# First stage without GpSimd: cosine and sine phases on shared rows, C times D formed once and spread by transfers, both terms added by TensorE

## The chip, the cores and the metric

The kernel runs on one core of one Trainium2 chip, as one launch. The metric is device time in microseconds, the median of several runs. Engines are named as in the profile: PE is TensorE, DVE is VectorE, ACT is ScalarE, POOL is GpSimd, SP is SyncE, which issues most transfers (DMA). The five run side by side, each its own list of instructions in order, and wait for one another on semaphores.

## What is computed

The program is a small tower: a state-space mixing stage, an attention-like stage, a mixture of experts, a second (lightning) attention and a feed-forward layer with rounded weights. The change lies in the first:

```python
dt = exp(log_dt)                                  # (H,)   H = 256
Cc = C[..., 0] + 1j * C[..., 1]                   # (8, H, N)  N = 64
w  = -exp(log_w_real) + 1j * w_imag               # (H, N)
dtA = w * dt[:, None]
Cm = Cc * (exp(dtA) - 1.0) / w
K  = einsum('chn,hnl->chl', Cm, exp(dtA[:, :, None] * arange(512)))
out = 2 * K.real                                  # (8, 256, 512)
```

What follows (two attention stages, experts, feed-forward) takes this output and is the same in both kernels.

## The kernel before

`s4_stage` computes the formula in float32. The 64 values of n stand on partitions, twice: the upper half of the 128 partitions holds the same n again, so that one contraction over 128 partitions adds the product of real parts and that of imaginary parts. A position l = 64 a + 8 i + j is split in three digits of eight, so that exp(dtA l) is a product of three complex factors. Their tables are `tab[:, 0]` to `tab[:, 5]`, two for each digit (`STEP = (64, 8, 1)`), each 128 x 256 x 8.

**Prologue.** DVE loads its parameters, computes exponentials by a polynomial (L132 to L142), the decay exponent `are` and the reduced phase `fr` (L145 to L150). POOL multiplies `fr` by eight steps into `u` (L231), once for each digit. DVE brings each of six phases into range (`wrap`, L158 and L159), ACT takes its sine (L264) and DVE multiplies it by the decay (`damp`, L165), which ACT has computed with 24 exponentials (L258). Between, DVE forms D = (exp(dtA) - 1) / w in real and imaginary part (L173 to L194), and POOL six products and sums of C with D into `C1` and `C2` (L238 to L240).

**Loop.** Eight turns of two half turns, w = 0 and 1, each for 16 of the 256 features. DVE forms the positions' factor E in three instructions: two products (L214, L215) and a sum (L217). POOL forms G1 and G2, C1 and C2 times the tables of the first digit (L248). DVE adds G2 to G1 for the second eight features (L219), so that PE there needs one product; for the first eight PE takes two, G1 and G2, and adds them in PSUM (L289). ACT evicts PSUM in four instructions into `hT` (L273). E, G and PSUM have two buffers, one for each w. DVE and POOL wait, before they write buffer w again, until PE has read it (`s_mm[w]`); PE waits until ACT has evicted it (`s_ev[w]`).

SP loads parameters, constants and C (L118 to L120), and then clears the routed rows of the later mixture stage in HBM from the tile `zero` (L122), and waits for that. A barrier of all engines ends the stage (L294). The next stage's loads and its first LayerNorm come behind it.

Of the kernel before, what the change touches and what calls it, by code (L numbers as in the profile page):

```python
# [6 lines left out]
F32 = mybir.dt.float32  # L7
# [30 lines left out]
TWO_PI = 2.0 * np.pi * (1.0 - 2.0 ** -22)  # L38

# [18 lines left out]
def s4_stage(nc, hT, prm, xri, cst, rows_d):  # L58
# [9 lines left out]
    PEH = GH // 2  # L68
    STEP = (64, 8, 1)
    N_FR = 25  # L70
    with ExitStack() as ctx:
# [38 lines left out]
        s_u, s_D, s_E, s_G, s_Gs = (sem(f"s4_{n}") for n in ("u_ready", "D_ready", "E_ready", "G_terms_ready", "G_terms_summed"))  # L110
        s_mm = [sem(f"s4_sums_ready{w}") for w in range(2)]
        s_ev = [sem(f"s4_sums_read{w}") for w in range(2)]
        OFF, RAD = 24, 32
        block = ctx.enter_context(nc.Block())

        @block.sync
        def _(sp):
            sp.dma_start(par[:], prm).then_inc(s_par, 16)  # L118
            sp.dma_start(cs[:], cst).then_inc(s_par, 16)
            sp.dma_start(C[:], xri).then_inc(s_x, 16)  # L120
            sp.wait_ge(s_zero, 1)
            sp.dma_start(rows_d.rearrange("(p r) f -> p r f", p=P), zero[:].unsqueeze(1).to_broadcast([P, NTL * ST // P, 2 * D])).then_inc(s_fill, 16)  # L122
            sp.wait_ge(s_fill, 16)

        @block.vector
        def _(dve):
            v = nc.vector
            st = Steps(dve, s_dve)
            dve.wait_ge(s_par, 32)

            y = par[:, 0:2, :]
            st.link(v.tensor_scalar(k[:], y, float(1 / np.log(2.0)), MAGIC, ALU.mult, ALU.add))  # L132
            st.link(v.tensor_scalar(k[:], k[:], MAGIC, 127.0, ALU.subtract, ALU.min))
            st.link(v.tensor_scalar(k[:], k[:], -126.0, None, ALU.max))
            st.link(v.scalar_tensor_tensor(out=r[:], in0=k[:], scalar=-0.693145751953125, in1=y, op0=ALU.mult, op1=ALU.add))
            st.link(v.scalar_tensor_tensor(out=r[:], in0=k[:], scalar=-1.4286068203094172e-06, in1=r[:], op0=ALU.mult, op1=ALU.add))
            st.link(v.tensor_scalar(kb[:], k[:], 127.0, float(2 ** 23), ALU.add, ALU.mult))
            st.link(v.tensor_scalar(pol[:], r[:], 1 / 5040.0, 1 / 720.0, ALU.mult, ALU.add))
            for c in (1 / 120.0, 1 / 24.0, 1 / 6.0, 0.5, 1.0, 1.0):
                st.link(v.tensor_tensor(pol[:], pol[:], r[:], ALU.mult))  # L140
                st.link(v.tensor_scalar(pol[:], pol[:], c, None, ALU.add))
            st.link(v.tensor_tensor(ex[:], pol[:], kb[:].bitcast(F32), ALU.mult))  # L142
            dt, ea, wi = ex[:, 0, :], ex[:, 1, :], par[:, 2, :]

            st.link(v.scalar_tensor_tensor(out=are[:], in0=ea, scalar=-1.0, in1=dt, op0=ALU.mult, op1=ALU.mult))  # L145
            st.link(v.tensor_tensor(fr[:], wi, dt, ALU.mult))
            st.link(v.tensor_scalar(fr[:], fr[:], float(1 / (2 * np.pi)), None, ALU.mult))
            st.link(v.tensor_scalar(t0[:], fr[:], MAGIC, MAGIC, ALU.add, ALU.subtract))
            st.n += 1
            v.tensor_tensor(fr[:], fr[:], t0[:], ALU.subtract).then_inc(s_dve, 1)  # L150
            dve.wait_ge(s_dve, st.n)
            assert st.n == N_FR

            def wrap(n, w):

                q = 2 * n + w
                dve.wait_ge(s_u, n + 1)
                st.link(v.tensor_scalar(kk[:, w], u[:, n % 2], cs[:, OFF + q:OFF + q + 1], MAGIC, ALU.add, ALU.add))  # L158
                v.scalar_tensor_tensor(out=kk[:, w], in0=kk[:, w], scalar=MAGIC, in1=u[:, n % 2], op0=ALU.subtract, op1=ALU.subtract).then_inc(s_ph, 1)  # L159

            def damp(n, w):
                q = 2 * n + w
                dve.wait_ge(s_dec, n + 1)
                dve.wait_ge(s_wave, q + 1)
                v.tensor_tensor(tab[:, q], kk[:, w], tab[:, 2 * n + 1], ALU.mult).then_inc(s_tab, 1)  # L165
                dve.wait_ge(s_tab, q + 1)
# [15 lines left out]
            L(v.tensor_tensor(t0[:], ea, ea, ALU.mult))  # L182
            L(v.tensor_tensor(t3[:], wi, wi, ALU.mult))
            L(v.tensor_tensor(t0[:], t0[:], t3[:], ALU.add))
            L(v.tensor_scalar(t0[:], t0[:], 0.5, None, ALU.mult))
            L(v.reciprocal(t0[:], t0[:]))
            L(v.tensor_tensor(Dr[:], t2[:], wi, ALU.mult))
            L(v.tensor_tensor(t3[:], t1[:], ea, ALU.mult))
            L(v.tensor_tensor(Dr[:], Dr[:], t3[:], ALU.subtract))
            L(v.tensor_tensor(Dr[:], Dr[:], t0[:], ALU.mult))  # L190
# [31 lines left out]
        @block.gpsimd  # L222
        def _(pool):
            g = nc.gpsimd
            g.memset(zero[:], 0.0).then_inc(s_zero, 1)
            pool.wait_ge(s_dve, N_FR)
            for n in range(3):
                if n == 2:
                    pool.wait_ge(s_ph, 2)
                m = cs[:, 8 * n:8 * n + 8].unsqueeze(1).to_broadcast([P, CH, 8])  # L230
                g.tensor_tensor(u[:, n % 2], fr[:].unsqueeze(2).to_broadcast([P, CH, 8]), m, ALU.mult).then_inc(s_u, 1)  # L231

            pool.wait_ge(s_D, 1)
            pool.wait_ge(s_x, 16)
            st = Steps(pool, s_pool)
            Db = [d[:].unsqueeze(1).to_broadcast([P, B, CH]) for d in (Dr, Di)]
            for Cx, second, op in ((C1, 0, ALU.subtract), (C2, 1, ALU.add)):
                st.link(g.tensor_tensor(Cx[:], C[:, 0], Db[second], ALU.mult))  # L238
                st.link(g.tensor_tensor(Cw[:], C[:, 1], Db[1 - second], ALU.mult))
                st.link(g.tensor_tensor(Cx[:], Cx[:], Cw[:], op))  # L240
            pool.wait_ge(s_tab, 2)
            full = [P, GH, B, 8]
            with pool.Fori(0, NIT // 2) as it:
                for w in range(2):
                    hs = bass.ds(it * (2 * GH) + w * GH, GH)
                    pool.wait_ge(s_mm[w], it)
                    for Gx, Cx, Px in ((G1, C1, tab[:, 0]), (G2, C2, tab[:, 1])):
                        g.tensor_tensor(Gx[:, w], Cx[:, :, hs].rearrange("p c h -> p h c").unsqueeze(3).to_broadcast(full),  # L248
                                        Px[:, hs, :].unsqueeze(2).to_broadcast(full), ALU.mult).then_inc(s_G, 1)

        @block.scalar
        def _(act):
            a = nc.scalar
            act.wait_ge(s_dve, N_FR)
            a.activation(th[:], are[:], ACT.Tanh, scale=0.5).then_inc(s_small, 1)
            for n in range(3):
                for j in range(8):
                    ins = a.activation(tab[:, 2 * n + 1, :, j], are[:], ACT.Exp, scale=float(STEP[n] * j))  # L258
                ins.then_inc(s_dec, 1)
# [1601 lines left out]
```

## Time and profile before

| | us |
|---|---|
| median of 3 runs | 1607.96 |
| lowest, highest run | 1607.75, 1610.36 |
| profiled execution | 1609.36 |
| its span | 1607.60 |
| mean granted clock of PE, share of full speed | 0.902 |

| engine | busy us | share of the span |
|---|---|---|
| PE | 1208.3 | 75% |
| DVE | 972.7 | 61% |
| ACT | 671.9 | 42% |
| POOL | 302.8 | 19% |

The span is the time between the first and the last instruction of the profiled execution; 1.76 us lie around it. Busy shares are means over stages with different limits, so the rows below are read by stretch. A row of the timeline gives the start, the time to the end of the group, the engine, the line and operation, what is written and read, and how many instructions were merged. A matmul on float32 stands in the trace as two instructions.

### The profile page before, as it was taken

What the parts mean: (1) busy time and instruction counts of PE and PEld (TensorE: products, weight loads), DVE (VectorE), ACT (ScalarE), POOL (GpSimd) and SP (SyncE); (2) the same over time, 40 slices, a digit from 0 to 9 for tenths busy, and PEclk for the clock granted to TensorE, in tenths of its full rate; (3) what the DMA queues carried; (4) which work ended last, traced back from release to release, by engine and by line L of the source; (5) the groups of instructions that cost most, each with busy time, mean ns of one, the idle gap of its engine ahead of it and who ended that gap; (6) DMA issues with size and microseconds to landing.
All of it is one profiled execution on the core that took longest, in us unless ns stands there. A gap on an engine that the chain in (4) does not pass through costs nothing. (4 is left out here: it accounts for less than half of the span.)

```text
span 1607.6 us, 19467 instructions
## 1 busy us (share of the span) xinstructions
PE 1208.3 (75%) x7165; PEld 683.5 (43%) x7187; DVE 972.7 (61%) x1317; ACT 671.9 (42%) x1162; POOL 302.8 (19%) x173
## 2 busy tenths in 40 slices
PE   0013337999953999999999999421999999977998
PEld 0013323444422444447777777211444444433443
DVE  7999962565446322237777777474262625267997
ACT  4022323777741422126666665144323232315554
POOL 3866742133121222000000000440000000000000
PEclk9996557999975999999999999755999999998999
DMA  9000022424240511114666675442210101010001
GB/s 359 4 0 0 0 82 101 189 87 189 105 170 11 197 63 64 53 69 171 249 254 256 253 266 191 131 118 92 118 53 0 52 1 51 12 29 7 32 26 40
DMA packets 38270, 166.62 MB, mean 104 GB/s; under 512 B 4160, under 2 KB 4544, under 8 KB 33728
## 3 DMA queue, kind: packets, MB, share of 16 engines
q1 hardware_dynamic: 29776, 136.96, 23.0%
q0 software_dynamic: 8432, 28.84, 5.2%
q8 instruction: 38, 0.62, 0.2%
q14 instruction: 24, 0.20, 0.0%
HBM read 129.08 MB, written 36.70 MB: 103 GB/s over the span
## 5 line engine op out<-in xcount | busy, mean ns | idle before, releaser
L289 PE MATMUL s_ps<-s_G,s_E 128*64 128x64 f32 x768 | 44.1, 301 | 183.6 <-DVE s_E L217 179.3
L573 PE MATMUL at_ps<-xn,at_W 128*128 (+1 forms) x384 | 176.1, 618 | 7.9 <-DVE xn L412 7.9
L989 PE MATMUL mo_ps<-xn,mo_shared_weights 128*128 128x512 f16 x576 | 130.6, 384 | 7.9 <-DVE mo_shared_weights L1182 7.9
L573 PEld LDWEIGHTS at_ps<-xn,at_W 128*128 128x128 f32 x384 | 75.9, 199 | 105.2 <-issue 105.2
L289 PEld LDWEIGHTS s_ps<-s_G,s_E 128*64 128x64 f32 x768 | 40.5, 207 | 187.1 <-issue 181.7
L248 POOL TENSOR_TENSOR s_G<-s_C,s_tab 128x1024 f32 x32 | 95.7, 3021 | 42.0 <-PE s_ps L289 41.6
L989 PE MATMUL mo_ps<-mo_tile_x,mo_tile_weights 128*128 128x256 f16 (+1 forms) x864 | 98.0, 275 | 2.2 <-DVE mo_tile_x L1214 2.2
L989 PEld LDWEIGHTS mo_ps<-mo_tile_x,mo_tile_weights 128*128 128x128 f16 (+1 forms) x864 | 88.7, 107 | 12.3 <-issue 2.3
L989 PE MATMUL mo_ps<-mo_tile_x,mo_shared_weights 128*128 128x256 f16 (+1 forms) x792 | 89.9, 276 | 2.0 <-DVE mo_tile_x L1214 2.0
L1459 PE MATMUL li_pj<-hT,li_W 128*128 x384 | 85.5, 385 | 6.2 <-DVE li_W L1400 6.2
L989 PEld LDWEIGHTS mo_ps<-xn,mo_shared_weights 128*128 128x128 f16 x576 | 56.2, 99 | 73.7 <-DVE mo_shared_weights L1182 8.0
L989 PEld LDWEIGHTS mo_ps<-mo_tile_x,mo_shared_weights 128*128 128x128 f16 (+1 forms) x792 | 81.4, 107 | 11.3 <-ACT mo_tile_x L1136 2.2
L1201 DVE SCALAR_TENSOR_TENSOR mo_hf<-mo_ps,mo_hidden_scale,mo_si 128x512 f32<-128x512 f32 x24 | 18.0, 750 | 107.8 <-PE mo_ps L989 107.8
L972 POOL DMA_DIRECT2D mo_ys<-mo_rows x23 | 16.5, 717 | 352.3 <-DVE mo_rows L1221 352.3
L1418 DVE SCALAR_TENSOR_TENSOR li_vt<-li_pj,li_product_scales,li_bv 128x512 f32<-128x512 f32 x16 | 12.0, 751 | 106.7 <-PE li_pj L1467 85.5
L660 DVE CUSTOM_DVE_ANT_0 at_junk<-at_qkv 128x256 f32<-128x256 f32 x32 | 24.2, 793 | 84.7 <-ACT at_qkv L592 84.7
L273 ACT ACTIVATE hT<-s_ps 64x256 f32 x64 | 38.7, 605 | 87.7 <-PE s_ps L289 87.1
L1187 DVE SCALAR_TENSOR_TENSOR mo_tile_weights<-mo_raw,mo_weight_scales,mo_tile_weights 128x1408 f16<-128x1408 f32 (+1 forms) x36 | 62.3, 1729 | 21.3 <-ACT mo_tile_weights L1110 21.3
L1478 PE MATMUL li_sc<-li_work,li_qk 128*128 128x512 f32 x128 | 62.5, 611 | 11.6 <-DVE li_work L1425 7.2
L1370 ACT ACTIVATE li_work<-li_qk 32x256 f32<-32x256 f32 x128 | 52.9, 413 | 41.7 <-PE li_sc L1480 40.0
L1187 DVE SCALAR_TENSOR_TENSOR mo_shared_weights<-mo_raw,mo_weight_scales,mo_shared_weights 128x1408 f16<-128x1408 f32 (+1 forms) x33 | 57.1, 1729 | 20.2 <-ACT mo_shared_weights L1110 20.2
L1361 ACT ACTIVATE li_qk<-li_pj,li_bqk,li_product_scales 128x512 f32<-128x512 f32 x32 | 24.9, 777 | 104.4 <-PE li_pj L1459 104.4
(311 smaller groups left out, 2538.1 us busy)
## 6 DMA issues: line engine op xcount, KB each, us to landing
mo_raw<-in_mo_we SPq DMA_DIRECT2D x23, 2176.0 KB, 8.5
at_moe_weights<-in_mo_wn SPq DMA_DIRECT2D x12, 1536.0 KB, 8.7
mo_xs<-s_zero SPq DMA_DIRECT2D x1, 11776.0 KB, 39.4
mo_tile_rows<-mo_xs SPq DMA_DIRECT2D x23, 512.0 KB, 9.2
mo_ys<-mo_rows POOLq DMA_DIRECT2D x23, 512.0 KB, 3.2
at_ffn_weights<-in_ff_w SPq DMA_DIRECT2D x8, 1024.0 KB, 4.9
li_ffn_weights<-in_ff_w SPq DMA_DIRECT2D x16, 512.0 KB, 3.6
mo_raw<-in_mo_ws SPq DMA_DIRECT2D x3, 1536.0 KB, 6.5
```

The source lines that it names most:

```text
L248: g.tensor_tensor(Gx[:, w], Cx[:, :, hs].rearrange("p c h -> p h c").unsqueeze(3).to_broadcast(full), Px[:, hs, :].unsqueeze(2).to_broadca ...
L273: ins = a.activation(dst, ps[64 * ch:64 * ch + 64, w, :, :, :, odd], ACT.Copy)
L289: mm = nc.tensor.matmul(ps[half:half + 64, w, h // 2], Et[:, w, h, :], Gx[:, w, h], start=(n == 0), stop=(n == len(terms) - 1), skip_group ...
L573: mm = nc.tensor.matmul(ps[:, p, m], W[:, kc, m * D + fc * P:m * D + fc * P + P], xn[:, bass.ds(t, 1), kc].squeeze(1), start=(kc == 0), st ...
L660: ins = v.tensor_tensor_reduce(junk2[:, p, b * S:b * S + S], qkv[:, p, 1, b * S:b * S + S], qkv[:, p, 2, b * S:b * S + S], 1.0, 0.0, ALU.m ...
L989: mm = nc.tensor.matmul(dst, w[a], x[b], start=(first and i == 0), stop=(last and i == 2))
L1187: v.scalar_tensor_tensor(out=wcut(wt[j % 2][:, 1], k), in0=wcut(raw[:, (j + 1) % 2], k), scalar=ws[:, k:k + 1], in1=wcut(wt[j % 2][:, 0], ...
L1201: v.scalar_tensor_tensor(out=hf[:, k % 2], in0=u_ps, scalar=kup[:, 0:1], in1=si[:, k % 2], op0=ALU.mult, op1=ALU.mult).then_inc(s_hf, 1)
L1361: a.activation(qk[:, i % 2, i // 2], pj[:, p], ACT.Identity, scale=dq[:, i % 2:i % 2 + 1], bias=bqk[:, i % 2, i // 2:i // 2 + 1]).then_inc ...
L1370: ins = a.activation(qz[r, g % 2, j], qk[r, 0, fc, b * S:b * S + S], ACT.Copy)
L1459: mm = nc.tensor.matmul(dst, W[:, m, a, kc, fc * P:fc * P + P], x[b][:, kc], start=(kc + n == 0), stop=(kc == QD - 1 and n == 2))
L1478: nc.tensor.matmul(sc[:, LO[j]], qk[:, 1, fc, b * S:b * S + P], qz[:, g % 2, 2 * j:2 * j + 2], start=True, stop=True)
```

## The change

POOL keeps only the clearing of `zero`. What it did goes elsewhere:

- **Phases.** Cosine and sine of a digit differ by a quarter turn. Before, each of the six tables had a phase of its own on all 128 partitions. After, one phase row serves both: the lower 64 partitions hold the phase with a quarter added, the upper 64 the phase itself, so that there are three wraps in place of six. ACT takes sines of one half into either half (`wave`), with sign and quarter in scale and bias: ten instructions, eight of them on 64 partitions, in place of six on 128.
- **Products with the steps.** The first `u` is formed by DVE, the other two by 16 scaled copies on ACT.
- **C times D.** Formed once by three DVE instructions on 128 partitions: the lower half holds what goes to `C1`, the upper what goes to `C2`. Four transfers of 64 partitions copy each half to both halves of `C1` and `C2`. SP issues them, and the fill of the routed rows comes behind them. C times D and its second term lie in the room of `tab[:, 0]` and `tab[:, 1]`, so ACT's last three sines wait for the transfers.
- **Order.** The digits are worked in the order 1, 2, 0. ACT has its small sines first, then the copies, the exponentials and the sines; the functions alternate between two table sets more often. Decays have a tile of their own (`dec`). `u`, E and G share one room.
- **Loop.** DVE forms E as before and then both G products; its half-size sum is gone. PE takes two products for each of the 16 features.

The core of the diff; in the rest, tiles are cut from shared room and L is short for the linked issue that waits for its own result:

```diff
         @block.sync
             sp.dma_start(C[:], xri).then_inc(s_x, 16)
+            sp.wait_ge(s_CD, 1)
+            for Cx, half in ((C1, LO), (C2, HI)):
+                for to in (LO, HI):
+                    sp.dma_start(Cx[to], U[half]).then_inc(s_C, 16)
             sp.wait_ge(s_zero, 1)
             sp.dma_start(rows_d..., zero...).then_inc(s_fill, 16)
             sp.wait_ge(s_fill, 16)
         @block.vector
-            wrap(0, 0)
-            wrap(0, 1)
+            L(v.tensor_tensor(u[ORDER[0]], fr[:].unsqueeze(2).to_broadcast([P, CH, 8]), m, ALU.mult))
+            def wrap(i):
+                n = ORDER[i]
+                if i:
+                    dve.wait_ge(s_u, i)
+                    dve.wait_ge(s_ph, i)
+                L(v.tensor_scalar(kk, u[n], cs[:, OFF:OFF + 1], MAGIC, ALU.add, ALU.add))
+                v.scalar_tensor_tensor(out=u[n], in0=kk, scalar=MAGIC, in1=u[n], op0=ALU.subtract, op1=ALU.subtract).then_inc(s_ph, 1)
+            wrap(0)
+            L(v.tensor_tensor(t3[:], wi, wi, ALU.mult))
+            L(v.tensor_tensor(t2[:], ea, ea, ALU.mult))
+            L(v.tensor_tensor(t3[:], t2[:], t3[:], ALU.add))
+            L(v.tensor_scalar(t3[:], t3[:], 0.5, None, ALU.mult))
+            L(v.reciprocal(t3[:], t3[:]))
             dve.wait_ge(s_small, 3)
...
+            v.tensor_tensor(Dp[LO], t0[LO], t3[LO], ALU.mult)
+            v.scalar_tensor_tensor(out=Dp[HI], in0=t2[HI], scalar=-1.0, in1=t3[HI], op0=ALU.mult, op1=ALU.mult)
+            v.tensor_tensor(Dq[LO], t2[LO], t3[LO], ALU.mult)
+            L(v.tensor_tensor(Dq[HI], t0[HI], t3[HI], ALU.mult))
+            wrap(1)
+            dve.wait_ge(s_x, 16)
+            L(v.tensor_tensor(U, C[:, 0], Dp[:].unsqueeze(1).to_broadcast([P, B, CH]), ALU.mult))
+            L(v.tensor_tensor(Cw, C[:, 1], Dq[:].unsqueeze(1).to_broadcast([P, B, CH]), ALU.mult))
+            v.tensor_tensor(U, U, Cw, ALU.add).then_inc(s_CD, 1)
+            wrap(2)
+            dve.wait_ge(s_dec, 3)
+            for i, n in enumerate(ORDER):
+                for w in range(2):
+                    dve.wait_ge(s_wave, 2 * i + w + 1)
+                    ins = v.tensor_tensor(tab[:, 2 * n + w], tab[:, 2 * n + w], dec[:, n], ALU.mult)
+                    ins.then_inc(s_tab, 1)
+            dve.wait_ge(s_tab, 6)
+            dve.wait_ge(s_C, 64)
...
                     v.tensor_tensor(e1, e1, e2, ALU.add).then_inc(s_E, 1)
-                    dve.wait_ge(s_G, it * 4 + (2 * w + 2))
-                    v.tensor_tensor(G1[:, w, PEH:], G1[:, w, PEH:], G2[:, w, PEH:], ALU.add).then_inc(s_Gs, 1)
+                    for Gx, Cx, Px in ((G1, C1, tab[:, 0]), (G2, C2, tab[:, 1])):
+                        v.tensor_tensor(Gx[:, w], Cx[:, :, hs].rearrange("p c h -> p h c").unsqueeze(3).to_broadcast(full),
+                                        Px[:, hs, :].unsqueeze(2).to_broadcast(full), ALU.mult).then_inc(s_G, 1)
         @block.scalar
+            act.wait_ge(s_dve, N_ARE)
+            a.activation(th[:], are[:], ACT.Tanh, scale=0.5).then_inc(s_small, 1)
             act.wait_ge(s_dve, N_FR)
+            a.activation(sh[:], fr[:], ACT.Sin, scale=TWO_PI / 2).then_inc(s_small, 1)
+            a.activation(chf[:], fr[:], ACT.Sin, scale=TWO_PI / 2, bias=cs[:, RAD:RAD + 1]).then_inc(s_small, 1)
+            for n in ORDER[1:]:
+                for j in range(8):
+                    ins = a.activation(u[n][:, :, j], fr[:], ACT.Copy, scale=float(STEP[n] * j))
+                ins.then_inc(s_u, 1)
+            for n in ORDER:
+                for j in range(8):
+                    ins = a.activation(dec[:, n, :, j], are[:], ACT.Exp, scale=float(STEP[n] * j))
+                ins.then_inc(s_dec, 1)
+            def wave(q, to, half, sign):
+                n = q // 2
+                bias = cs[half, RAD + 1:RAD + 2] if half == LO and sign < 0 else cs[half, RAD:RAD + 1] if half == LO else 0.0
+                return a.activation(tab[to, q], u[n][half], ACT.Sin, scale=-sign * TWO_PI, bias=bias)
+            act.wait_ge(s_ph, 1)
+            wave(2, LO, LO, 1)
+            wave(2, HI, LO, 1).then_inc(s_wave, 1)
+            wave(3, LO, HI, -1)
+            wave(3, HI, HI, 1).then_inc(s_wave, 1)
+            act.wait_ge(s_ph, 2)
+            a.activation(tab[:, 4], u[2], ACT.Sin, scale=-TWO_PI, bias=cs[:, RAD + 2:RAD + 3]).then_inc(s_wave, 1)
+            wave(5, LO, HI, 1)
+            wave(5, HI, LO, 1).then_inc(s_wave, 1)
+            act.wait_ge(s_ph, 3)
+            act.wait_ge(s_C, 64)
+            a.activation(tab[:, 0], u[0], ACT.Sin, scale=cs[:, RAD + 3:RAD + 4], bias=cs[:, RAD + 2:RAD + 3]).then_inc(s_wave, 1)
+            wave(1, LO, HI, -1)
+            wave(1, HI, LO, -1).then_inc(s_wave, 1)
         @block.tensor
-                        terms = (G1, G2) if h < PEH else (G1,)
-                        if h == PEH:
-                            pe.wait_ge(s_Gs, it * 2 + w + 1)
-                        for n, Gx in enumerate(terms):
+                        for n, Gx in enumerate((G1, G2)):
```

## Rows read from the trace of the kernel before

**Rows 1.** Busy us by stretch: length, engines (instructions), granted clock, DMA share, GB/s.

```profile
0.00:106.76 106.76, 0.00 (x0) 0.00 (x0) 96.46 (x66) 26.85 (x35) 63.87 (x18) 1.00 0.37 137
190.11:206.01 15.90, 5.97 (x96) 5.47 (x96) 15.83 (x9) 4.84 (x8) 11.52 (x4) 0.50 0.00 0
...
340.00:350.00 10.00, 10.00 (x31) 5.70 (x31) 9.79 (x10) 5.33 (x18) 7.76 (x3) 0.66 0.72 300
```

**Rows 2.** Timeline of the prologue: start us, us, engine, line, operation, tiles, count.

```profile
17.71 7.40 POOL L231 TENSOR_TENSOR s_u<-s_fr,s_cst 128x2048 f32<-128x2048 f32 x2 [16.01 <-DVE s_fr L150]
17.98 11.35 ACT L258 ACTIVATE s_tab<-s_are 128x256 f32<-128x256 f32 x24
...
26.23 2.29 DVE L159 SCALAR_TENSOR_TENSOR s_kk<-s_kk,s_u 128x2048 f32<-128x2048 f32 x1
28.44 1.28 DVE L158 TENSOR_SCALAR s_kk<-s_u,s_cst 128x2048 f32<-128x2048 f32 x1
29.35 1.28 ACT L260 ACT_TABLE_LOAD   x1
...
30.65 0.42 ACT L260 ACTIVATE s_sh<-s_fr 128x256 f32<-128x256 f32 x1
...
31.37 3.88 ACT L264 ACTIVATE s_kk<-s_kk,s_cst 128x2048 f32<-128x2048 f32 x2
...
32.29 1.75 DVE L174 RECIPROCAL s_t<-s_t 128x256 f32<-128x256 f32 x1
...
36.62 0.29 DVE L177 TENSOR_SCALAR s_t<-s_t 128x256 f32<-128x256 f32 x1
...
37.41 0.42 DVE L179 TENSOR_TENSOR s_t<-s_t 128x256 f32<-128x256 f32 x1
...
59.06 5.36 POOL L240 TENSOR_TENSOR s_C<-s_C,s_Cw 128x2048 f32<-128x2048 f32 x1
60.10 6.46 DVE L159 SCALAR_TENSOR_TENSOR s_kk<-s_kk,s_u 128x2048 f32<-128x2048 f32 x1
...
106.76 1.22 DVE L214 TENSOR_TENSOR s_E<-s_tab 128x1024 f32 x1 [0.44 <-DVE s_tab L165]
```

**Rows 3.** Timeline of the loop, from a half turn's first matmul on.

```profile
190.14 2.85 PE L289 MATMUL s_ps<-s_G,s_E 128*64 128x64 f32 x48 [8.56 <-DVE s_E L217]
190.43 1.21 DVE L214 TENSOR_TENSOR s_E<-s_tab 128x1024 f32 x1
191.56 1.21 DVE L215 TENSOR_TENSOR s_Ew<-s_tab 128x1024 f32 x1
192.81 1.23 DVE L217 TENSOR_TENSOR s_E<-s_E,s_Ew 128x1024 f32<-128x1024 f32 x1
...
193.20 11.52 POOL L248 TENSOR_TENSOR s_G<-s_C,s_tab 128x1024 f32 x4 [4.38 <-PE s_ps L289]
193.95 2.63 DVE L219 TENSOR_TENSOR s_G<-s_G 128x512 f32<-128x512 f32 x1
...
196.50 3.15 DVE L214 TENSOR_TENSOR s_E<-s_tab 128x1024 f32 x1
```

**Rows 4.** Timeline of the stage's end and the next stage's first instructions.

```profile
226.08 1.64 PE L289 MATMUL s_ps<-s_G,s_E 128*64 128x64 f32 x48 [1.27 <-DVE s_E L217]
227.86 2.40 ACT L273 ACTIVATE hT<-s_ps 64x256 f32 x4 [0.42 <-PE s_ps L289]
231.17 0.17 DVE L1772 MEMSET ones<- 128x128 f32 x1 [4.73 <-PEq L294]
...
231.61 0.33 SPq L505 DMA_DIRECT2D at_W<-in_at_w  x1
```

**Rows 5.** DMA issues: tiles, engine, operation, count, KB each, median us to landing.

```profile
mo_xs<-s_zero SPq DMA_DIRECT2D x1, 11776.0 KB, 39.4
...
li_ffn_weights<-in_ff_w SPq DMA_DIRECT2D x16, 512.0 KB, 3.6
...
s_C<-in_s_x SPq DMA_DIRECT2D x1, 2048.0 KB, 10.5
```

More of the change, by code:

```diff
@@ L67, in s4_stage, with sem @@
     NIT = CH // GH
-    PEH = GH // 2
     STEP = (64, 8, 1)
-    N_FR = 25
+    ORDER = (1, 2, 0)
+    LO, HI = slice(0, 64), slice(64, P)
+    used = []
+    def sem(name):
+        used.append(nc.alloc_semaphore(name))
+        return used[-1]
     with ExitStack() as ctx:
@@ L123, in _ @@
             sp.wait_ge(s_fill, 16)
+        @block.gpsimd
+        def _(pool):
+            nc.gpsimd.memset(zero[:], 0.0).then_inc(s_zero, 1)
         @block.vector
@@ L128, in _ @@
             st = Steps(dve, s_dve)
+            L = st.link
             dve.wait_ge(s_par, 32)
             y = par[:, 0:2, :]
[L132 to L135, printed above, removed]
@@ L136, in _ @@
-            st.link(v.scalar_tensor_tensor(out=r[:], in0=k[:], scalar=-1.4286068203094172e-06, in1=r[:], op0=ALU.mult, op1=ALU.add))
-            st.link(v.tensor_scalar(kb[:], k[:], 127.0, float(2 ** 23), ALU.add, ALU.mult))
-            st.link(v.tensor_scalar(pol[:], r[:], 1 / 5040.0, 1 / 720.0, ALU.mult, ALU.add))
+            L(v.tensor_scalar(k[:], y, float(1 / np.log(2.0)), MAGIC, ALU.mult, ALU.add))
+            L(v.tensor_scalar(k[:], k[:], MAGIC, 127.0, ALU.subtract, ALU.min))
+            L(v.tensor_scalar(k[:], k[:], -126.0, None, ALU.max))
@@ L139, in _ @@
+            L(v.scalar_tensor_tensor(out=r[:], in0=k[:], scalar=-0.693145751953125, in1=y, op0=ALU.mult, op1=ALU.add))
+            L(v.scalar_tensor_tensor(out=r[:], in0=k[:], scalar=-1.4286068203094172e-06, in1=r[:], op0=ALU.mult, op1=ALU.add))
+            L(v.tensor_scalar(kb[:], k[:], 127.0, float(2 ** 23), ALU.add, ALU.mult))
+            L(v.tensor_scalar(pol[:], r[:], 1 / 5040.0, 1 / 720.0, ALU.mult, ALU.add))
             for c in (1 / 120.0, 1 / 24.0, 1 / 6.0, 0.5, 1.0, 1.0):
-                st.link(v.tensor_tensor(pol[:], pol[:], r[:], ALU.mult))
@@ L141, in _ @@
-                st.link(v.tensor_scalar(pol[:], pol[:], c, None, ALU.add))
-            st.link(v.tensor_tensor(ex[:], pol[:], kb[:].bitcast(F32), ALU.mult))
+                L(v.tensor_tensor(pol[:], pol[:], r[:], ALU.mult))
+                L(v.tensor_scalar(pol[:], pol[:], c, None, ALU.add))
+            L(v.tensor_tensor(ex[:], pol[:], kb[:].bitcast(F32), ALU.mult))
             dt, ea, wi = ex[:, 0, :], ex[:, 1, :], par[:, 2, :]
-            st.link(v.scalar_tensor_tensor(out=are[:], in0=ea, scalar=-1.0, in1=dt, op0=ALU.mult, op1=ALU.mult))
@@ L146, in _ @@
[L146 to L151, printed above, removed]
-            assert st.n == N_FR
[L154 to L166, printed above, removed]
-            wrap(0, 0)
-            wrap(0, 1)
+            L(v.scalar_tensor_tensor(out=are[:], in0=ea, scalar=-1.0, in1=dt, op0=ALU.mult, op1=ALU.mult))
+            assert st.n == N_ARE
+            L(v.tensor_tensor(fr[:], wi, dt, ALU.mult))
@@ new lines, in _ @@
+            L(v.tensor_scalar(fr[:], fr[:], float(1 / (2 * np.pi)), None, ALU.mult))
+            L(v.tensor_scalar(t0[:], fr[:], MAGIC, MAGIC, ALU.add, ALU.subtract))
+            L(v.tensor_tensor(fr[:], fr[:], t0[:], ALU.subtract))
+            assert st.n == N_FR
+            m = cs[:, 0:8].unsqueeze(1).to_broadcast([P, CH, 8])
+            L(v.tensor_tensor(u[ORDER[0]], fr[:].unsqueeze(2).to_broadcast([P, CH, 8]), m, ALU.mult))
[6 more added lines that the diff above has]
+                v.scalar_tensor_tensor(out=u[n], in0=kk, scalar=MAGIC, in1=u[n], op0=ALU.subtract, op1=ALU.subtract).then_inc(s_ph, 1)
@@ L181, in _ @@
             L(v.scalar_tensor_tensor(out=t2[:], in0=t2[:], scalar=2.0, in1=chf[:], op0=ALU.mult, op1=ALU.mult))
[L182 to L190, printed above, removed]
+            L(v.tensor_tensor(t0[:], t2[:], wi, ALU.mult))
+            L(v.tensor_tensor(sh[:], t1[:], ea, ALU.mult))
+            L(v.tensor_tensor(t0[:], t0[:], sh[:], ALU.subtract))
             L(v.tensor_tensor(t1[:], t1[:], wi, ALU.mult))
@@ L257, in _ @@
+            for n in ORDER[1:]:
                 for j in range(8):
-                    ins = a.activation(tab[:, 2 * n + 1, :, j], are[:], ACT.Exp, scale=float(STEP[n] * j))
-                ins.then_inc(s_dec, 1)
-            a.activation(sh[:], fr[:], ACT.Sin, scale=TWO_PI / 2).then_inc(s_small, 1)
-            a.activation(chf[:], fr[:], ACT.Sin, scale=TWO_PI / 2, bias=cs[:, 39:40]).then_inc(s_small, 1)
-            for q in range(6):
-                act.wait_ge(s_ph, q + 1)
-                a.activation(kk[:, q % 2], kk[:, q % 2], ACT.Sin, scale=-TWO_PI, bias=cs[:, RAD + q:RAD + q + 1]).then_inc(s_wave, 1)
+                    ins = a.activation(u[n][:, :, j], fr[:], ACT.Copy, scale=float(STEP[n] * j))
+                ins.then_inc(s_u, 1)
@@ L284, in _ @@
                         half = 64 * (h % 2)
[L285 to L290 removed]
+                        for n, Gx in enumerate((G1, G2)):
+                            mm = nc.tensor.matmul(ps[half:half + 64, w, h // 2], Et[:, w, h], Gx[:, w, h],
+                                                  start=(n == 0), stop=(n == 1), skip_group_check=True)
                     mm.then_inc(s_mm[w], 1)
@@ L297, in s4_constants @@
 def s4_constants():
-    c = np.zeros((P, 40), np.float32)
-    c[:, 0:8] = 64 * np.arange(8)
-    c[:, 8:16] = 8 * np.arange(8)
-    c[:, 16:24] = np.arange(8)
-    off = [(.25, .5), (.5, .75), (.25, .25), (.5, 0), (.25, 0), (0, .25)]
-    for q, (lo, hi) in enumerate(off):
-        c[:64, 24 + q], c[64:, 24 + q] = lo, hi
-        c[:64, 32 + q], c[64:, 32 + q] = lo * TWO_PI, hi * TWO_PI
-    c[:, 39] = TWO_PI / 4
+    c = np.zeros((P, NCS), np.float32)
+    c[:, 0:8] = 8 * np.arange(8)
+    c[:64, OFF] = .25
+    c[:, RAD] = TWO_PI / 4
+    c[:, RAD + 1] = -TWO_PI / 4
+    c[:64, RAD + 2] = TWO_PI / 4
+    c[:64, RAD + 3], c[64:, RAD + 3] = -TWO_PI, TWO_PI
     return c
```

80 lines of the change are left out of this document (18 added, 62 removed).

## The prediction

> **What bounds the kernel now.** I read the busy table of the page first: DVE and PE are busy over half of the span, GpSimd (POOL) a fifth, so no engine fills the whole span and each stage must be read by itself. The change touches only the first stage, so the second view is busy time by stretch [rows 1]: in the 106.76 us before the stage's loop DVE is busy 96.46, and in one turn of the loop 15.83 of 15.90. DVE sets the pace of both parts, and POOL is busy beside it for 63.87 and 11.52 us. The third view, instructions in order of time, shows what that costs. One and the same scalar_tensor_tensor on 128x2048 takes 2.29 us at 26.23, with POOL between two jobs, and 6.46 us at 60.10, inside POOL's product of 59.06 to 64.42 and the next [rows 2]. In the loop E's product L214 takes 1.21 us before POOL starts at 193.20 and 3.15 us at 196.50, inside POOL's 11.52 us [rows 3]. So DVE is the bound, and POOL's work at its side stretches it by a factor of 2.6 to 2.8. The stage ends at 231.17, when DVE passes the stage's closing barrier and makes the first write of the next [rows 4]. Nothing of the later stages starts before, the next stage's weight load neither (issued at 231.61), so what the first stage saves the end should save too.
>
> **Part 1: the loop.** Removed: POOL's two G products for each half turn and DVE's half-size sum L219. Added: both G products on DVE, and 8 more second terms on PE. DVE's starts without POOL stand in [rows 3]: 1.13 us from E's first product to its second, 1.25 to the sum (it waits for both), 1.14 for anything that follows without a wait. The new half turn is E product, E product, sum, G product, G product: 1.13 + 1.25 + 3 x 1.14 = 5.80 us. No row shows a G product on DVE. Same engine and size, two float32 operands, one of them repeated eight times in a row: that is L214, 1.21 us. What differs is that C1 and C2 are read with a step of 256 floats from one c to the next. Bounds: below, none under 1.21, since no two-operand row on 1024 elements is faster; above, POOL's own 11.52 / 4 = 2.88. I take 1.21, the same engine. Sixteen half turns: 16 x 5.80 = 92.8 us, against 231.17 - 106.76 = 124.4 with the tail in it.
>
> On the step size a page of the Trainium skill could speak against the change: "SBUF — State Buffer" (its note on SBUF cachelines) says that each access that crosses to a new 16-byte line pays unless at least two accesses hit one line. Here each element of C1 is read eight times before the step, so by that rule too the product stays at 1.21; no row of before shows it.
>
> Does a new wait bind? Each half turn gives PE 32 float32 products for 24, recorded as 64 instructions for 48: at the lower clock (1.2 GHz, granted 0.50 in that turn [rows 1]) 48 take 2.85 us [rows 3], so 64 take 3.80, and at the higher 1.64 / 48 x 64 = 2.19 [rows 4]. ACT's four evictions take 2.40 [rows 4]. Both are under 5.80, and sums and G have two buffers, so DVE comes back to a buffer 5.80 us after handing it over, when PE is 2 us done. The wait on PE costs nothing; queued behind it on DVE would be the next E products. If PE took over 5.8 us it would be the bound.
>
> Tail: PE now starts after the last G product, not before it: 3.80 + 0.1, then ACT 2.40, then the barrier, 231.17 - (227.86 + 2.40) = 0.9 [rows 4]: 7.2 us after DVE's end, 5.6 at the higher clock.
>
> **Part 2: the prologue.** Up to the reduced phase (POOL starts on it at 17.71) nothing changes. From there I add DVE's instructions at their durations without POOL plus 0.04 for the linked wait [rows 2]: 2048 elements two-operand 2.33, tensor_scalar 1.32; 256 elements 0.46 and 0.33, reciprocal 1.79.
> - first u product 2.33, first wrap 1.32 + 2.29 = 3.6
> - five for 1/|w|^2: 3 x 0.46 + 0.33 + 1.79 = 3.5
> - D: nine (2 x 0.33 + 1.79 + 6 x 0.46 = 5.2), six more (2.8), four on 64 partitions (1.7; I take a half-height operation as a full one)
> - second wrap 3.6, C times D 3 x 2.33 = 7.0
>
> Sum 29.7: C times D is ready at 47.4. Third wrap to 51.0, then six dampings of 2.3 at the same two-operand rate.
>
> ACT from 17.71: a table load 1.3, two small sines 0.8, sixteen scaled copies at the exponentials' 11.35 / 24 = 0.47 (the same strided write) 7.6, load 1.3, 24 exponentials 11.35, load 1.3, seven sines of 1.94 (3.88 for two) 13.6: 54.9. The sine of tab 0 waits for the spread, since C times D lies in tab 0; behind it on ACT are the last two sines, behind these DVE's last damping and the loop.
>
> The spread is new: four transfers of 512 KB within SBUF, issued from 47.4. The trace has no such transfer. Bounds [rows 5]: four loads of 512 KB at 3.6 us for one, each further one at the fill's 11776 KB / 39.4 us = 1.7: 8.7; the load of C, as many bytes, 10.5. Below, if the first costs 2 us less, 6.7; above, 10.5 and 1.7 for issuing, 12.2. I take 9, near the first: landed at 56.4. Three sines 5.8: 62.2; damping 2.3 and a wait: the loop starts at **64.6**, where it started at 106.76.
>
> Table loads: ACT's last load at 29.35 lasts 1.28, and the next activation starts at 30.65, 0.02 us after it [rows 2]; I count 1.3 each. The Trainium skill, "ScalarE: Activation LUTs" (What ACT_TABLE_LOAD costs), gives about 2.66 us for a switch, a drain included. By that ACT would be at the spread's wait at 59.0 instead of 54.9, and the time 2.6 us longer; the trace, with 0.02 us between load and activation, disagrees, and the row decides.
>
> The fill of the routed rows (39.4 us [rows 5]) moves behind the spread in SP's queue: it runs from about 49 to 90 instead of 2 to 42. SP's wait for it, which the closing barrier needs, is covered by the loop to 157; without that cover it would cost what is left of it. Dropping POOL's three u products, six C products and its loop frees the path of nothing but the contention.
>
> **Sum.** 64.6 + 92.8 = 157.4, tail 7.2, stage end 164.6 against 231.17: **66.6 us saved**, 42 of them before the loop and 24 in loop and tail. The profiled execution took 1609.36 (span 1607.60, 1.76 around it) and would take 1542.8; the median of the runs is 1607.96, 1.4 below the profiled one, so the forecast for the median is **1541.4 us**. What comes next late in the stage is DVE still, now without company.
>
> The later stages should only shift. One thing there may not be rigid: between 340 and 350 PE is busy throughout and the granted clock is 0.66 [rows 1], between the two levels, so it falls within work. Such a fall costs at most some 5 us of that stretch; met or missed elsewhere, it gives plus or minus 4.
>
> **The rivals.**
> *Later start.* The spread lands at 12.2 us, the sines and copies on ACT take longer than their nearest rows: loop at 70 to 74, time 1547 to 1551. For it: ACT's list ends at 54.9, with no slack to the spread. Against it: each length has a close row. Chance 0.10.
>
> *Strided read.* A G product costs DVE between 1.5 and POOL's 2.88 because of the 256-float step: plus 16 x 2 x (0.3 to 1.67) = 9 to 53 us, 1551 to 1595. Against it: L214 also jumps between repeats and runs at 1.21. Chance 0.07.
>
> *Slower than before.* The same mechanism decides the sign where a half turn costs (231.17 - 7.2 - 64.6) / 16 = 9.96 us, that is where a G product on DVE takes 3.2 us, 2.7 times the row that it is like and more than POOL needs. At 3.5 us the time would be 1617. Chance 0.02.
>
> *Not POOL.* The change doesn't do what its absence suggests: DVE's slow instructions come from something else that stays. Then the loop's E work keeps about (1.21 + 3.15) / 2 a piece, 3 x 2.2 + 2 x 2.2 = 11 us a half turn, and the stage saves only a little of its prologue: 1600 to 1610. Against it: every slow DVE row here lies inside a POOL row and every fast one outside. Chance 0.02, half of it within 0.2%.
>
> **How the numbers follow.** Forecast (1534 to 1547) 0.79, the rivals as above. A measurement of this kernel tells about 0.2%, 3.2 us, from no change. Low end: spread at 6.7, the higher clock in the tail and the clock's fall missed, 1534. High end: the later start whole, the clock's 4 on top and a G product of 1.3: 1558. The range 1534 to 1558 then leaves out the two thirds of the strided read above it, the slower case, the last rival and about 0.05 of the rest. Faster 0.97, same 0.01, slower 0.02.
>
> **What would show it.** After the change no DVE row of 2048 elements over 2.4 us and none of 1024 over 1.3; the loop at about 64, of period 11.6 with DVE busy throughout and PE's rows of 64 at 3.8 or less; the spread landed 9 us after C times D; stage end near 165; from there on the old trace, shifted. I am wrong if a G product takes longer than L214, if PE or ACT ends the loop's waits, if the loop waits for the spread past 74, or if the later stages don't keep their lengths.

## The result and the profile after

The changed kernel takes 1544.02 us, median of 4 runs (1542.02 to 1546.39), against 1608.21 for the kernel before (1607.75 to 1610.36): a ratio of 0.960, interval 0.958 to 0.962. The forecast was 1541.4, in a range of 1534 to 1558. The four runs lie in two pairs, near 1542 and near 1546, and the median between them; the last experiment takes this up. The profiled execution took 1542.22, its span is 1540.3.

Busy time and instructions of each engine, from the page of the kernel after:

```profile
PE 1213.1 (79%) x7421; PEld 692.6 (45%) x7443; DVE 907.2 (59%) x1333; ACT 689.8 (45%) x1184; POOL 160.1 (10%) x132
```

Busy time by stretch of the kernel after: the prologue, one turn of the loop (two half turns) and everything behind the first stage.

```profile
0.00:68.54 68.54, 0.00 (x0) 0.00 (x0) 58.24 (x65) 45.02 (x57) 1.15 (x5) 1.00 0.40 125
86.08:97.68 11.60, 5.50 (x128) 5.18 (x128) 11.53 (x11) 5.04 (x9) 0.00 (x0) 0.82 0.30 113
168.67:1540.30 1371.63, 1159.64 (x6397) 641.92 (x6419) 756.58 (x1188) 606.33 (x1063) 158.92 (x127) 0.92 0.30 111
```

and the last of these in the kernel before:

```profile
231.17:1607.60 1376.43, 1164.12 (x6397) 643.08 (x6419) 757.10 (x1188) 606.34 (x1063) 158.25 (x127) 0.92 0.30 110
```

The prologue takes 68.54 us where it took 106.76, a turn 11.60 where it took 15.90 [rows 1], and DVE is busy for 11.53 of a turn: it is still the bound. The rest of the program, the same instructions, took 4.8 us less in this execution; that is followed up below.

The timeline of the prologue after, from the sixteen scaled copies to the first E product:

```profile
18.37 7.66 ACT L244 ACTIVATE s_room<-s_fr 128x256 f32<-128x256 f32 x16
...
38.73 1.28 ACT L255 ACT_TABLE_LOAD   x1
40.02 4.01 ACT L255 ACTIVATE s_tab<-s_room,s_cst 64x2048 f32<-64x2048 f32 x2
...
44.73 2.29 DVE L206 TENSOR_TENSOR s_tab<-s_tab 128x2048 f32<-128x2048 f32 x1
...
47.05 5.66 SPq L127 DMA_DIRECT2D s_C<-s_tab  x4
...
50.46 8.89 DVE L212 TENSOR_TENSOR s_tab<-s_tab,s_dec 128x2048 f32<-128x2048 f32 x4
...
52.76 2.28 SPq L129 DMA_DIRECT2D mo_xs<-s_zero  x1
59.74 2.09 ACT L268 ACTIVATE s_tab<-s_room,s_cst 128x2048 f32<-128x2048 f32 x1 [5.88 <-DMA s_C<-s_tab]
...
63.78 2.00 ACT L255 ACTIVATE s_tab<-s_room,s_cst 64x2048 f32<-64x2048 f32 x1
65.81 2.29 DVE L212 TENSOR_TENSOR s_tab<-s_tab,s_dec 128x2048 f32<-128x2048 f32 x1 [1.65 <-ACT s_tab L255]
68.54 1.23 DVE L225 TENSOR_TENSOR s_room<-s_tab 128x1024 f32 x1 [0.44 <-DVE s_tab L212]
```

C times D is ready at 47.02 (the sum of 44.73 plus 2.29). ACT then stands idle for 5.88 us, in brackets on the row of 59.74, and what it waits for is the spread. The dampings take 2.2 each, with no POOL row near; [rows 2] has an instruction of this size at 6.46.

The last half turn and the tail of the kernel after:

```profile
155.55 1.22 DVE L225 TENSOR_TENSOR s_room<-s_tab 128x1024 f32 x1
...
156.69 1.22 DVE L226 TENSOR_TENSOR s_room<-s_tab 128x1024 f32 x1
157.94 1.22 DVE L228 TENSOR_TENSOR s_room<-s_room 128x1024 f32<-128x1024 f32 x1
159.08 2.35 DVE L230 TENSOR_TENSOR s_room<-s_C,s_tab 128x1024 f32 x2
...
161.49 3.74 PE L292 MATMUL s_ps<-s_room 128*64 128x64 f32 x64 [2.06 <-DVE s_room L230]
165.37 2.40 ACT L279 ACTIVATE hT<-s_ps 64x256 f32 x4 [3.29 <-PE s_ps L292]
168.67 0.17 DVE L1772 MEMSET ones<- 128x128 f32 x1 [7.24 <-PEq L296]
```

These answer to [rows 3] and [rows 4]. Both G products together take 2.35 us, so one costs what L214 costs. From the first E product at 68.54 to DVE's last end at 161.43 are 92.9 us; the tail is 7.24.

### The profile page after: what moved, and what is told of

It reads as the page before. It is cut to its first block and busy times, and to the rows that moved or that the text cites. A ratio compares the mean times of both kernels' runs of the same rounds, so it can differ in the third digit from the quotient of the medians.

```text
span 1540.3 us, 19933 instructions
## 1 busy us (share of the span) xinstructions
PE 1213.1 (79%) x7421; PEld 692.6 (45%) x7443; DVE 907.2 (59%) x1333; ACT 689.8 (45%) x1184; POOL 160.1 (10%) x132
## 5 line engine op out<-in xcount | busy, mean ns | idle before, releaser
L292 PE MATMUL s_ps<-s_room 128*64 128x64 f32 x1024 | 53.5, 294 | 111.8 <-DVE s_room L230 111.8
L292 PEld LDWEIGHTS s_ps<-s_room 128*64 128x64 f32 x1024 | 50.7, 201 | 114.3 <-DVE s_room L230 114.3
L1087 PE MATMUL mo_ps<-mo_ident,mo_raw 128*128 128x128 f16 x128 | 15.8, 312 | 66.2 <-DVE mo_raw L1261 66.2
L989 PE MATMUL mo_ps<-mo_hd,mo_shared_weights 128*128 128x512 f16 x288 | 65.9, 379 | 0.0
## 6 DMA issues: line engine op xcount, KB each, us to landing
mo_xs<-s_zero SPq DMA_DIRECT2D x1, 11776.0 KB, 38.6
```

The costliest lines, as they stand in the source:

```text
L292: mm = nc.tensor.matmul(ps[half:half + 64, w, h // 2], Et[:, w, h], Gx[:, w, h], start=(n == 0), stop=(n == 1), skip_group_check=True)
L989: mm = nc.tensor.matmul(dst, w[a], x[b], start=(first and i == 0), stop=(last and i == 2))
```

## The experiments

All stage ends below are read as here, at DVE's first write of the next stage: 231.17 before, 168.67 after, 62.5 apart. A kernel for which no median is given ran once.

**The loop alone, and the prologue alone.** One kernel puts the new loop behind the old prologue, the other the old loop behind the new prologue.

```diff
 # loop alone, in the kernel before: POOL ends after C1 and C2
-                    v.tensor_tensor(G1[:, w, PEH:], G1[:, w, PEH:], G2[:, w, PEH:], ALU.add)...
+                    for Gx, Cx, Px in ((G1, C1, tab[:, 0]), (G2, C2, tab[:, 1])):
+                        v.tensor_tensor(Gx[:, w], ...)
-                        terms = (G1, G2) if h < PEH else (G1,)
+                        terms = (G1, G2)
```

> The loop of the changed kernel (both G products on DVE, two products for each feature on PE) behind the prologue of the kernel before, in which POOL still forms the u products and C times D. Theory (the gain is DVE without POOL at its side, in the loop as in the prologue): half turns of 5.80 us; the prologue's last instructions, which before ran beside POOL's first G products (83 to 98 us), go at their lone speed, some 5.5 us less, so the loop starts near 101 and the stage ends near 101 + 92.8 + 7.2 = 201, 30 us before the 231.17 of before. Rival 1 (the gain is the prologue's alone): stage end within 8 us of 231. Rival 2 (the loop's gain needs the new prologue, for instance its shared room): half turns over 6.5 us.

```profile
99.57 1.23 DVE L215 TENSOR_TENSOR s_E<-s_tab 128x1024 f32 x1 [0.44 <-DVE s_tab L165]
...
105.37 1.22 DVE L215 TENSOR_TENSOR s_E<-s_tab 128x1024 f32 x1
...
199.34 0.17 DVE L1763 MEMSET ones<- 128x128 f32 x1 [6.88 <-PEq L285]
```

> The prologue of the changed kernel in front of the loop of before (POOL forms G, DVE adds the second half, PE takes one product there). Theory: the loop starts at 68.5 as in the changed kernel; turns of 15.9 us come back with POOL, and the first half turn waits for POOL's first two products, some 6 us that before were hidden in the prologue: stage end 68.5 + 124.4 + 6 = 199, 32 us before 231.17. The two halves of the change then add up to the whole, 30 + 32 against 62.5. Rival (loop and prologue share a gain, or one hides behind the other): the two sums differ from 62.5 by over 8 us.

```profile
68.64 1.23 DVE L236 TENSOR_TENSOR s_room<-s_tab 128x1024 f32 x1 [0.44 <-DVE s_tab L223]
68.67 18.01 POOL L144 TENSOR_TENSOR s_room<-s_C,s_tab 128x1024 f32 x6 [66.97 <-DVE s_tab L223]
69.78 3.15 DVE L237 TENSOR_TENSOR s_room<-s_tab 128x1024 f32 x1
...
202.59 0.17 DVE L1785 MEMSET ones<- 128x128 f32 x1 [5.94 <-PEq L309]
```

Timelines of the two kernels, the first E product, the next and the stage end. The loop alone saves 231.17 - 199.34 = 31.8 us, with half turns of 5.80; the prologue alone 28.6, where 32 was expected. Together 60.4 of the 62.5, so each half carries about half of the gain, and neither hides behind the other. In the second kernel E's second product is back at 3.15 us as soon as POOL's row begins.

**POOL's company alone.** To the changed kernel one POOL product for each half turn is added, into a tile that nobody reads; then, in another kernel, two POOL memsets instead.

```diff
+                    pool.wait_ge(s_mm[w], it)
+                    nc.gpsimd.tensor_tensor(side[:], C1[:, :, hs]..., tab[:, 0][:, hs, :]..., ALU.mult).then_inc(s_co, 1)
```

> The changed kernel, with one extra POOL product for each half turn, of the form and size of the removed G products, into a tile that nobody reads; no engine waits for POOL within the loop. Theory (POOL's company is what slowed DVE): before, a turn of 15.9 us held 8.2 us of DVE's work at lone durations and four POOL products, so a product costs DVE (15.9 - 8.2) / 4 = 1.9 us: 16 of them make the loop 30 us longer, half turns of 7.7 us, DVE rows of 3 us inside POOL's rows, stage end near 199. Rival (the slow rows came from something else, which the change happened to remove): half turns stay at 5.80 and the stage ends at 168.7.

```profile
81.88 4.29 DVE L241 TENSOR_TENSOR s_room<-s_C,s_tab 128x1024 f32 x2
82.52 2.57 POOL L143 TENSOR_TENSOR s_side<-s_C,s_tab 128x1024 f32 x1 [7.44 <-PE s_ps L303]
...
199.57 0.17 DVE L1783 MEMSET ones<- 128x128 f32 x1 [7.04 <-PEq L307]
```

> The changed kernel, with two extra POOL memsets of 128x1024 float32 for each half turn, into a tile that nobody reads; nobody waits for them within the loop. POOL writes here and reads nothing. Theory A (POOL holds up DVE only where it reads its operands beside DVE's two): half turns stay at 5.80, stage end 168.7. Theory B (any POOL instruction on tiles does): DVE's two-operand rows inside memset rows stretch as before, about 0.65 us for each us of POOL; with memsets of 1 to 2 us, two for each half turn, 20 to 40 us more, stage end 190 to 210.

```profile
83.81 2.35 DVE L240 TENSOR_TENSOR s_room<-s_C,s_tab 128x1024 f32 x2
84.22 1.96 POOL L143 MEMSET s_side<- 128x1024 f32 x2 [3.84 <-PE s_ps L302]
...
168.50 0.17 DVE L1782 MEMSET ones<- 128x128 f32 x1 [6.93 <-PEq L306]
```

Sixteen products that no engine waits for bring back 30.9 us, 1.93 each: the rival "not POOL" falls. The rows show how. Two G products on DVE take 2.35 us alone and 4.29 here. POOL's row runs from 82.52 to 85.09, and DVE's pair ends at 86.17, 1.08 after POOL: the second product did its work after POOL had ended. Sixteen pairs of memsets, 30.4 us of busy POOL, leave everything where it was: 168.50. So it is not a busy POOL that holds up DVE's two-operand instructions, but one that reads tiles.

The Trainium skill, "SBUF — State Buffer" (Who interferes with whom), says both: a DVE instruction with two inputs in SBUF contends with a GpSimd instruction that reads SBUF, not with one that only writes it, and whoever came first keeps the shared way for its whole instruction. The 1.08 us and the 168.50 agree with it.

In the prologue of the kernel before, an instruction with one tensor operand was held up too:

```profile
21.54 4.66 DVE L158 TENSOR_SCALAR s_kk<-s_u,s_cst 128x2048 f32<-128x2048 f32 x1 [3.92 <-POOL s_u L231]
```

It ends 1.09 us after POOL's products, which run to 25.11, and the same instruction at 28.44 takes 1.28 [rows 2]. A reciprocal, also with one, took its 1.75 us inside POOL's row (32.29 [rows 2]) as at 40.50 outside any. So the split is not simply between one operand and two, and whether POOL's memsets hold up such a tensor_scalar was not tried.

**Where the loop's start went.** Three more kernels take up the 3.9 us by which the loop started later than forecast. First, C times D in place in the tile of C, so that ACT's last sines don't wait for the spread:

```diff
-        U, Cw = (tab[:, q]... for q in range(2))
+        U, Cw = C[:, 0], C[:, 1]
...
-            act.wait_ge(s_C, 64)
```

> The changed kernel, with C times D formed in place in the tile of C, so that the last three sines no longer wait for the spread. Theory (the spread, landed at 59.7 and not at 56.4, held ACT for 5.9 us and with it the loop's start): ACT ends its sines near 60, DVE its six dampings back to back near 64.2, and DVE is then the bound of the prologue; loop start 64.5, not 68.5, stage end near 164.6, median near 1540. Rival (something else is as late): loop start within 1 us of 68.5.

```profile
50.80 13.29 DVE L212 TENSOR_TENSOR s_tab<-s_tab,s_dec 128x2048 f32<-128x2048 f32 x6
...
64.53 1.23 DVE L225 TENSOR_TENSOR s_room<-s_tab 128x1024 f32 x1 [0.44 <-DVE s_tab L212]
...
164.51 0.17 DVE L1771 MEMSET ones<- 128x128 f32 x1 [7.09 <-PEq L295]
```

As expected: the six dampings now run back to back, and the loop starts 4.0 us earlier. The median is 1539.99, ratio 0.958 (0.956 to 0.960), which the time alone can't tell from the changed kernel's (0.958 to 0.962); the timeline can. The spread was the last thing before the loop, and what comes next is DVE itself.

Second, the fill first in SP's queue, as before the change:

> The changed kernel, with the fill of the routed rows issued at the start again, before the wait for C times D, so that the spread has the DMA engines to itself from 47 on. Theory 1 (the fill, issued at 52.8 while the spread was under way, shared its rings): the spread lands at 56 to 58 and the loop starts that much earlier. Theory 2 (the spread's own rate of some 200 GB/s, seen in the stretch of 48 to 53 too, is what makes it 12.7 us): it lands at 59.7 within 0.7 us. In both the fill ends before 45 and costs nothing.

Third, the spread as two whole transfers, `sp.dma_start(Cx[:], U)` for C1 and C2. This leaves wrong halves in both, so the kernel's output is not the right one and only its times are of use:

> The changed kernel, with the spread as two transfers of 128 partitions in place of four of 64, the same bytes; C1 and C2 both get C times D as it lies, so their halves are not the right ones and the output differs. Theory 1 (64 partitions at a time use half of the ways into SBUF): 2 MB at some 400 GB/s, landed near 54 to 55, before ACT asks for it at 53.9, loop start 64 to 65. Theory 2 (a copy within SBUF runs at 200 GB/s whatever its shape): landed near 59 again.

The spread's stretch by DMA share and GB/s (last two columns), with the fill first, and then with whole transfers:

```profile
48.00:53.00 5.00, 0.00 (x0) 0.00 (x0) 4.96 (x3) 4.94 (x4) 0.00 (x0) 1.00 0.92 184
53.00:59.00 6.00, 0.00 (x0) 0.00 (x0) 6.00 (x4) 1.23 (x1) 0.00 (x0) 1.00 0.87 197
```

```profile
48.00:54.00 6.00, 0.00 (x0) 0.00 (x0) 5.96 (x4) 5.87 (x3) 0.00 (x0) 1.00 0.96 367
```

and the timeline of the kernel with whole transfers:

```profile
47.09 1.19 SPq L126 DMA_DIRECT2D s_C<-s_tab  x2
...
54.58 2.10 ACT L267 ACTIVATE s_tab<-s_room,s_cst 128x2048 f32<-128x2048 f32 x1 [0.67 <-DMA s_C<-s_tab]
...
64.23 1.22 DVE L224 TENSOR_TENSOR s_room<-s_tab 128x1024 f32 x1 [0.43 <-DVE s_tab L211]
```

With the fill out of the way the spread lands 12.1 us after C times D, against 12.7: theory 2, the fill had little to do with it. As whole transfers the same bytes land after 7.5 us, at 367 GB/s (17 of them the first packets of the fill) in place of 184 to 197: theory 1. The engines are 87 to 96% busy in both, so it is not a late issue; transfers of 64 partitions move at about half the rate. The whole transfers are also fewer and larger, but in both traces the spread is 256 packets of 8192 bytes, and a packet takes 641 ns (median) with 64 partitions and 325 with 128. SP's four issues take 5.66 us where the two whole ones take 1.19; that the half rate reaches back into SP's queue is likely, but was not tried by itself.

The Trainium skill has this: "SBUF — State Buffer" (Door 1: The DMA port swizzle) says that partitions 0 to 63 reach only 8 of 16 ports, about 218 GB/s, and all 128 reach 436. The two rates measured here agree with half and whole.

**Less work on DVE in the loop.** DVE leaves the sum of E out and PE takes four products for a feature:

```diff
-                    v.tensor_tensor(e1, e1, e2, ALU.add).then_inc(s_E, 1)
-                        for n, Gx in enumerate((G1, G2)):
+                        for n, (Ex, Gx) in enumerate(((Et, G1), (Et, G2), (Ew, G1), (Ew, G2))):
```

> The changed kernel, in whose loop DVE no longer adds the two products of E: PE multiplies each of them with G1 and G2, four products for a feature. DVE's half turn falls to 1.13 + 3 x 1.14 = 4.55 us, PE's rises to 128 recorded instructions: 7.6 us at the lower clock, 4.3 at the higher. Theory (a busier PE keeps the higher clock): half turns of 4.6 us, stage end near 149, median near 1525. Rival (PE becomes the bound at the lower clock for part of the loop): half turns of 5.5 to 7.6, stage end 165 to 200, no gain or a loss.

One turn of this loop by busy time, then the first 11 us of its matmuls, then DVE's first wait and the stage end in the timeline:

```profile
100.92:110.96 10.04, 9.56 (x256) 9.46 (x256) 9.18 (x10) 4.97 (x9) 0.00 (x0) 1.00 0.00 0
```

```profile
73.28:79.10 5.82, 5.82 (x94) 5.82 (x95) 4.43 (x4) 0.00 (x0) 0.00 (x0) 1.00 1.03 386
79.10:84.00 4.90, 4.81 (x133) 4.67 (x129) 3.10 (x3) 2.48 (x4) 0.00 (x0) 1.00 1.03 381
```

```profile
80.90 1.23 DVE L225 TENSOR_TENSOR s_room<-s_tab 128x1024 f32 x1 [3.19 <-PE s_ps L290]
...
159.69 0.17 DVE L1770 MEMSET ones<- 128x128 f32 x1 [8.51 <-PEq L294]
```

From 79.1 to the loop's end the clock is granted at 1.00. Before that the column says 1.00 only because the trace has no record of the clock there: PE's first 94 instructions take 62 ns each, close to the 58 of the lower clock (3.74 us for 64), the next 133 take 37, and DVE waits 3.19 us for PE at 80.90. So the rival's mechanism comes at the start of the loop, and no later. After it a half turn takes 5.02 us, not 4.55: PE is busy 9.56 of 10.04, at 37 ns for a recorded instruction where I had 34, and DVE waits for it. The stage ends 9.0 us earlier than the changed kernel's, though not near 149, median 1538.27, ratio 0.957 (0.955 to 0.958).

**Three edits together** (in place, the fill first, four products), and the changed kernel once more beside it:

> The changed kernel with three edits at once: C times D in place (no sine waits for the spread), the fill issued at the start, and no sum of E on DVE (four products for a feature on PE). Theory: the gains add, since the first moves the loop's start and the last its pace: loop start 64.4, half turns of 5.03 as in the run with four products, stage end 159.7 - 4.1 = 155.6, median near 1532 with the later stages' spread of some 4 us. Rival (the four products only had PE busy enough because of where the loop began, so the clock falls in it): half turns over 5.5 and a stage end past 163.

```profile
64.36 1.23 DVE L225 TENSOR_TENSOR s_room<-s_tab 128x1024 f32 x1 [0.44 <-DVE s_tab L212]
...
154.04 0.17 DVE L1769 MEMSET ones<- 128x128 f32 x1 [8.51 <-PEq L293]
```

The stage ends at 154.04, 14.6 us before the changed kernel's, and the median is 1532.41 (1531.78 to 1533.04, 5 runs), ratio 0.952 (0.951 to 0.954). The changed kernel had 1542.47 on the same chip at the same time, 0.959 (0.957 to 0.961). The slowest run with all three lies 8.8 us below the changed kernel's fastest here, 1541.83. In its trace the later stages took 1376.2 us (1530.2 - 154.04), as long as in the changed kernel's second trace below (1376.1), and against that trace its span is 14.0 us shorter.

> The changed kernel once more, unaltered, for the spread of its own runs and a second trace. Theory (the first stage is fixed to a few tenths of a microsecond, and what differs between runs, 1542.0 to 1546.4, is in the later stages, where PE's granted clock falls or doesn't): stage end 168 to 169, median 1542 to 1546, and where the span differs from 1540.3, rows of granted clock 0.50 inside PE's work that the first trace doesn't have. Rival: the first stage itself varies by over 2 us.

The same three stretches of the mixture stage in the changed kernel's second trace and then in its first; the last column but two is the granted clock:

```profile
650.00:664.00 14.00, 11.81 (x105) 9.88 (x103) 7.09 (x7) 5.76 (x8) 0.00 (x0) 0.88 0.15 54
664.00:669.00 5.00, 3.04 (x25) 2.33 (x23) 2.69 (x6) 3.27 (x4) 0.00 (x0) 0.85 0.00 0
669.00:678.00 9.00, 9.00 (x82) 7.98 (x81) 6.48 (x8) 4.74 (x7) 0.00 (x0) 0.90 0.66 246
```

```profile
650.00:664.00 14.00, 10.61 (x110) 9.56 (x108) 8.61 (x11) 6.57 (x10) 0.00 (x0) 1.00 0.14 45
664.00:669.00 5.00, 4.23 (x39) 3.83 (x40) 2.88 (x4) 3.88 (x5) 0.00 (x0) 1.00 0.00 0
669.00:678.00 9.00, 9.00 (x75) 6.72 (x74) 6.60 (x9) 5.13 (x9) 0.00 (x0) 1.00 0.82 306
```

The second trace's stage ends at 168.12, 0.55 from the first's; its span is 1544.2, 3.9 more. Aligned by their instructions, the second is 0.3 us behind the first at 652 us and 3.7 behind from 669 on. In between its granted clock is below 1.00 where the first's is not. The profiled execution of the kernel before has such falls there too (0.67 in 729 to 734), and its runs beside these go down to 1603.94 us, 5.5 below their median. That accounts for most of the 4.8 us that the later stages seemed to give: it comes and goes with the execution, by its times in the kernel before too. What decides whether the clock falls there was not tried.

## Why the prediction was right, step by step

- **DVE is the bound, and POOL's reading beside it is what stretches it.** Right in place and size. Half turns 5.80 forecast, 5.80 measured (11.60 a turn); a POOL product costs DVE 1.9 us, put back by itself. Not every slow DVE row is told from a fast one by POOL's rows alone, as the prediction's last rival had it: the reciprocal at 32.29 is fast inside one. And that rival's price doesn't follow from its condition: 16 half turns of 11 us would end the stage near 248 (64.6 + 176 + 7.2), later than the 231 of before.
- **G products at the price of L214.** Right: 2.35 us for two. The step of 256 floats costs nothing here, where each element is read eight times in a row; the strided rival and the slower one, which needed 3.2, fall.
- **New waits in the loop.** Right: PE's 64 instructions take up to 3.74, within 5.80; no wait of DVE on PE.
- **Tail.** 7.2 forecast, 7.24 measured, at the lower clock.
- **DVE's and ACT's lists.** C times D at 47.4 forecast, 47.02 measured; ACT before the spread's wait at 54.9, measured 53.86; table loads at 1.28 with the next activation 0.01 to 0.02 later, so the row decides rightly. The 2.66 us of the Trainium skill, "ScalarE: Activation LUTs" (What ACT_TABLE_LOAD costs), do not hold here.
- **The spread.** The term that was mis-sized: 9 us taken, bounds 6.7 to 12.2, 12.7 measured, outside the upper one. The rows nearest to it, loads of 512 KB and of C, go to 128 partitions; the spread moves 64 at a time, at about half the rate. That is 3.7 of the 4.1 us by which the stage end missed (168.67 for 164.6); 0.6 more are the three sines and the handing over (68.54 - 59.74 = 8.8, for 8.2), and 0.4 were gained before. It is the later start of the rivals, in a mild form.
- **Later stages only shift.** Right up to the clock: one trace gave 4.8 us more, the other 0.4 (1376.43 - 1376.08). The fall that the prediction names stayed (0.66 in 340 to 350 before, 0.66 in 277.5 to 287.5 after, 62.5 earlier); others came and went, for which its plus or minus 4 had room. In the profiled execution this offset the spread's miss, by luck, so that its 1542.22 lies nearer to the forecast 1542.8 than its steps do; the stage alone was 4.1 off.
- **The fill.** Covered, as forecast: 38.6 us, over before 95.

## What to carry to other kernels

Work on POOL beside a DVE that sets the pace isn't free when both read tiles: price it by DVE's rows inside and outside POOL's rows. Here a product on POOL held DVE up for 1.9 us, and the same product on DVE itself takes 1.14, so moving it there was a gain although DVE was the bound. When a transfer is new, look for a row with the same number of partitions, not only the same bytes. And before tuning the wait that a trace names, ask what ends next: here the spread's wait hid only 4 us of DVE's own list.

## What the runs showed that I had not expected

Transfers of 64 partitions within SBUF ran at 184 to 197 GB/s and those of 128 at 350 (the 367 without the fill's packets), with the DMA engines busy in both. POOL's memsets cost DVE nothing, 168.50 for 168.67. With four products for a feature PE was granted the clock at 1.00 from 79.1 to the loop's end, where the changed kernel had 0.64 in 100 to 160, so giving PE twice the work cost it less than twice the time: 4.78 us a half turn (9.56 / 2) for up to 3.74.
